# Loading and turning W1 later in the head, and giving all sums of ScalarE's products to GpSimd

**Profiler page.** One profiled execution on the slowest core, in us unless ns is written; L12 is line 12 of the kernel. 1 busy time (PEld: TensorE's weight loads), 2 busy tenths in 40 slices (PEclk: granted clock), 3 DMA queues, 4 the chain that ended last, 5 costly groups with the idle time before them and its releaser, 6 DMA issues.

```text
span 774.7 us, 12159 instructions
## 1 busy us (share of the span) xinstructions
PE 710.3 (92%) x3432; PEld 510.0 (66%) x3432; DVE 648.5 (84%) x1665; ACT 432.3 (56%) x1403; POOL 224.2 (29%) x247
## 2 busy tenths in 40 slices
PE   2778998989899999989999999899989999998977
PEld 0455666757667876656666777566766777676756
DVE  3568999999998679989998769989999769999960
ACT  2244666665665456565654546556666446666741
POOL 6761443034503116032801405212631001010100
PEclk9998999999999999999999999999999999999989
DMA  6420000000000000000000000000000000000000
GB/s 207 151 67 2 4 2 4 0 3 4 4 1 4 3 2 4 1 4 1 7 2 1 7 1 5 3 0 3 6 2 1 1 1 2 0 2 1 0 1 0
DMA packets 7819, 9.96 MB, mean 13 GB/s; under 512 B 3915, under 2 KB 6715, under 8 KB 7366
## 3 DMA queue, kind: packets, MB, share of 16 engines
q1 hardware_dynamic: 2630, 7.86, 2.9%
q0 software_dynamic: 5120, 1.29, 2.1%
HBM read 9.13 MB, written 0.00 MB: 12 GB/s over the span
## 4 chain that ended last, share of the span: by engine, by line
PE 59%; DVE 24%; issue 10%; POOL 5%; ACT 1%; DMA 0%; DVEq 0%; SPq 0%; ACTq 0%; POOLq 0%
PE x_ps L673 11%; DVE sums L564 11%; PE v_ps L648 7%; PE v_ps L649 6%; PE v_ps L650 6%; PE a_ps L648 5%; PE a_ps L649 5%; PE a_ps L650 5%; PE s_ps L699 5%; PE s_ps L780 4%; POOL e_first L299 2%; POOL e_sb L317 2%; DVE sums L510 2%; DVE scaled L502 2%; PE pair_ps L757 2%
## 5 line engine op out<-in xcount | busy, mean ns | idle before, releaser
L441 ACT ACTIVATE scaled<-a_ps,x0c 128x128 f32<-128x128 f32 x1216 | 349.6, 369 | 288.3 <-PE a_ps L650 287.3
L564 DVE SCALAR_TENSOR_TENSOR sums<-v_ps,x0c,sums 128x128 f32<-128x128 f32 x1024 | 286.3, 339 | 64.0 <-PE v_ps L650 63.3
L648 PE MATMUL v_ps<-w_hi,x_hi 128*128 128x512 f32 x320 | 188.7, 590 | 17.2 <-DVE sums L564 16.7
L317 POOL DMA_INDIRECT e_sb<-in_tables,ids_now x140 | 149.6, 1069 | 40.5 <-issue 38.8
L333 POOL TENSOR_TENSOR diag_sb<-x0c,eye_sb 128x320 f32<-128x320 f32 x64 | 51.6, 809 | 375.5 <-PE s_ps L780 375.1
L673 PE MATMUL x_ps<-z_sb,w_sb 117*128 117x512 f32 (+1 forms) x210 | 111.5, 612 | 19.9 <-DVE e_parts L462 10.4
L649 PE MATMUL v_ps<-w_lo,x_hi 128*128 128x512 f32 x320 | 127.2, 397 | 0.0
L650 PE MATMUL v_ps<-w_hi,x_lo 128*128 128x512 f32 x320 | 127.1, 397 | 0.0
L648 PE MATMUL a_ps<-w_hi,x_hi 128*128 128x512 f32 (+1 forms) x320 | 123.8, 387 | 0.0
L649 PE MATMUL a_ps<-w_lo,x_hi 128*128 128x512 f32 (+1 forms) x320 | 123.3, 385 | 0.0
L650 PE MATMUL a_ps<-w_hi,x_lo 128*128 128x512 f32 (+1 forms) x320 | 122.9, 384 | 0.0
(11 more groups left out here) (78 smaller groups left out, 634.5 us busy)
## 6 DMA issues: line engine op xcount, KB each, us to landing
w_sb<-in_w SPq DMA_DIRECT2D x1, 2496.0 KB
e_sb<-in_tables,ids_now POOLq DMA_INDIRECT x140
s_sb<-in_w SPq DMA_DIRECT2D x2, 1024.0 KB, 5.7
wt_sb<-in_wt SPq DMA_DIRECT2D x1, 768.0 KB
s_sb<-in_w SPq DMA_DIRECT2D x1, 512.0 KB, 9.6
wt_sb<-in_wt SPq DMA_DIRECT2D x1, 512.0 KB
w_raw<-in_w0a SPq DMA_DIRECT2D x1, 409.5 KB
w_raw<-in_w0b SPq DMA_DIRECT2D x1, 409.5 KB
```

The costliest lines, as they stand in the source:

```text
L317: pool.indirect_dma_start(out=e_sb[0:rows, i, :], out_offset=None, in_=tables, in_offset=bass.IndirectOffsetOnAxis(ap=ids_now[0:rows, 0, i ...
L441: last = nc.scalar.activation(scaled[:, s % 2, i, j, :], a_ps[n % 2][:, j * MAPS:(j + 1) * MAPS], ACT.Copy, scale=x0c[:, k % 4, s, lo + j: ...
L564: nc.vector.scalar_tensor_tensor(out=sums[:, s % 2, j, :], in0=v_ps[n % 2][:, j * MAPS:(j + 1) * MAPS], scalar=x0c[:, k % 4, s, lo + j:lo ...
L648: nc.tensor.matmul(to, high, w_high, start=True, stop=False)
```

**Starting point.**

| what | before |
|---|---|
| TensorE (PE) busy | 710.3 us, 92% |
| VectorE (DVE) busy | 648.5 us, 84% |
| ScalarE (ACT) busy | 432.3 us, 56% |
| GpSimd (POOL) busy | 224.2 us, 29% |
| chain that ended last | PE 59%, DVE 24%, issue 10%, POOL 5% |
| VectorE's tail of a tile, mean of 200 to 600 us | 1024 columns (L502) 1.23 us, 512 (L506) 0.72, 384 (L510) 0.62, 512 (L514) 0.68, 256 (L517) 0.42, 128 (L524) 0.32 |
| one 256-column add of it at 304.08 us, GpSimd's diag_sb at 303.93 to 305.62 us | 0.95 us |
| a 256-column add at 313.90 us, no GpSimd sum beside it | 0.41 us |
| GpSimd's add of 20 columns in the head (ids_now) | 0.24 us |

**Reference program.**

```python
# e: (512, 39, 16), gathered from 39 tables by ids; f0: (39*39, 128), f1 and f2: (128*39, 128)
x0 = xk = e
for W in (f0, f1, f2):
    b, f, d = x0.shape
    g = xk.shape[1]
    z = einsum('bfd,bgd->bfgd', x0, xk).reshape(b, f * g, d)
    xk = einsum('bpd,pm->bmd', z, W)
    outs.append(xk)
z = sum(concatenate(outs, axis=1), axis=-1)          # (512, 384)
h = concatenate([z, dense_ctx], axis=1)              # (512, 400)
h = maximum(h @ W_top1 + b_top1, 0)                  # 512 wide
h = maximum(h @ W_top2 + b_top2, 0)                  # 256 wide
y = h @ W_top3                                       # (512, 1)
```

**Patch.** In the head, W1's three pieces are loaded once the first gather has landed. The first piece is turned, rounded and split among the first x1 matmuls, the other two after slot -1, ahead of the first v product. The order of the 32x32 turns is changed so that consecutive ones go to different banks. In the long part VectorE's adds of `scaled` go to GpSimd: one in the tile's fifth step and three in the first three steps of the next tile. VectorE keeps `sums` (4 fields to 2), adds GpSimd's two fields in its fourth step and makes `x2t` in the fifth.

```diff
@@ -36,7 +37,8 @@
 LAST_A = A_FIELDS[-1][1] - A_FIELDS[-1][0]
 MACS = 1 + 4 * (GROUPS - 1)
 
-TAIL = 5
+POOL_SUMS = 3
+TAIL = 2
 
 
 W1_PIECES = [(0, 4), (4, 8), (8, 10)]
@@ -195,6 +197,8 @@
         a_group_done = sem("a_group_done")
         macs = sem("macs")
         scaled_ready = sem("scaled_ready")
+        pool_step = sem("pool_step")
+        pool_summed = sem("pool_summed")
         tail_step = sem("tail_step")
         x2t_ready = sem("x2t_ready")
 
@@ -222,12 +226,15 @@
 
             return not isinstance(t, int) or 0 <= 4 * t + k < CHUNKS
 
-        def slots(eng, one, first=None):
+        def slots(eng, one, first=None, second=None):
 
             one(0, -2)
             if first:
                 first()
-            for k in range(-1, PER_BT + 1):
+            one(0, -1)
+            if second:
+                second()
+            for k in range(PER_BT + 1):
                 one(0, k)
             with eng.Fori(1, B // BT - 1) as t:
                 for k in range(1, PER_BT + 1):
@@ -257,12 +264,14 @@
             sp.dma_start(sel_sb[:, 0:SEL_F], sel.bitcast(bf16)[:, 0:SEL_F]).then_inc(consts_in, 16)
             sp.dma_start(sel_sb[:, SEL_3:SEL_COLS], sel.bitcast(bf16)[:, SEL_3:SEL_COLS]).then_inc(consts_in, 16)
             sp.dma_start(eye_sb[:, :], eye_mask).then_inc(consts_in, 16)
-            for p, (lo, hi) in enumerate(W1_PIECES):
-                sp.dma_start(s_sb[:, GG * lo:GG * hi, :], w1[:, GG * lo:GG * hi, :]).then_inc(w1_in[p], 16)
             sp.dma_start(w0_raw[:, 0, :, :], w0a).then_inc(w0_in, 16)
             sp.dma_start(w0_raw[:, 1, :, :], w0b).then_inc(w0_in, 16)
             sp.dma_start(ids_sb[:, :, :], ids).then_inc(ids_in, 16)
             sp.dma_start(table_rows_sb[:, :, :], table_rows).then_inc(ids_in, 16)
+
+            sp.wait_ge(first_in[0], 16 * FQ)
+            for p, (lo, hi) in enumerate(W1_PIECES):
+                sp.dma_start(s_sb[:, GG * lo:GG * hi, :], w1[:, GG * lo:GG * hi, :]).then_inc(w1_in[p], 16)
             sp.wait_ge(first_in[1], 16 * FQ)
             sp.dma_start(w2_sb[:, :, :], w2).then_inc(late_in, 16)
             sp.dma_start(wt1_sb[:, :, :], wt1).then_inc(late_in, 16)
@@ -317,6 +326,31 @@
                     pool.indirect_dma_start(
                         out=e_sb[0:rows, i, :], out_offset=None, in_=tables,
                         in_offset=bass.IndirectOffsetOnAxis(ap=ids_now[0:rows, 0, i:i + 1], axis=0)).then_inc(e_in, 16)
+
+            def sum_scaled(t, k, h):
+
+                s, i = h // GROUPS, h % GROUPS
+                if i == GROUPS - 1 and exists(t, k):
+
+                    pool.wait_ge(scaled_ready, HALVES * 4 * t + HALVES * k + h)
+                    part = scaled[:, s % 2, :, :, :]
+                    nc.gpsimd.tensor_tensor(part[:, 0:2, :, :], part[:, 0:2, :, :], part[:, 2:4, :, :],
+                                            ALU.add).then_inc(pool_step, 1)
+                before = (k, s - 1) if s > 0 else (k - 1, SUBS - 1)
+                if i < POOL_SUMS and exists(t, before[0]) and (exists(t, k) or s == 0):
+                    tile = tile_of(t, before[0], before[1])
+                    part = scaled[:, before[1] % 2, :, :, :]
+                    pool.wait_ge(pool_step, POOL_SUMS * tile + i + 1)
+                    if i == 0:
+                        nc.gpsimd.tensor_tensor(part[:, 0, :, :], part[:, 0, :, :], part[:, 1, :, :],
+                                                ALU.add).then_inc(pool_step, 1)
+                    if i == 1:
+                        pool.wait_ge(scaled_ready, GROUPS * tile + GROUPS)
+                        nc.gpsimd.tensor_tensor(part[:, 0, 0:LAST_A, :], part[:, 0, 0:LAST_A, :],
+                                                part[:, GROUPS - 1, 0:LAST_A, :], ALU.add).then_inc(pool_step, 1)
+                    if i == 2:
+                        nc.gpsimd.tensor_tensor(part[:, 0, 0:2, :], part[:, 0, 0:2, :], part[:, 0, 2:4, :],
+                                                ALU.add).then_inc(pool_summed, 1)
 
             def slot(t, k):
                 diag_at, copy_at = s_at(k)
@@ -335,6 +369,7 @@
                             x0c[:, (k - 1) % 4, s:s + 1, :].broadcast_to([128, SB, F0 + 1]),
                             mask.rearrange("p (b a) -> p b a", a=1).broadcast_to([128, SB, F0 + 1]),
                             ALU.mult).then_inc(diag_ready, 1)
+                    sum_scaled(t, k, h)
                     if k % 2 == 1 and h == GATHER_AT + 1 and exists(t, k + 3):
 
                         nc.gpsimd.tensor_tensor(pace[:, :, :], table_rows_sb[:, :, :], table_rows_sb[:, :, :],
@@ -364,8 +399,6 @@
                                          w1_banks[r][:, 0:(hi - lo) * MAPS].rearrange("p (i m) -> p i m", m=MAPS),
                                          ACT.Copy).then_inc(w1_hi_ready, 1)
 
-            round_w1(0)
-            round_w1(1)
             turn_out(0)
 
             def slot(t, k):
@@ -443,7 +476,11 @@
                                                         scale=x0c[:, k % 4, s, lo + j:lo + j + 1])
                         last.then_inc(scaled_ready, 1)
 
-            slots(act, slot, lambda: round_w1(2))
+            def rest_of_w1():
+                round_w1(1)
+                round_w1(2)
+
+            slots(act, slot, lambda: round_w1(0), rest_of_w1)
 
         @block.vector
         def _(dve):
@@ -485,8 +522,6 @@
                                             w1_hi[:, 4 * lo + r:4 * hi:4, :].bitcast(fp32),
                                             ALU.subtract).then_inc(w1_lo_ready, 1)
 
-            low_w1(0)
-            low_w1(1)
             dve.wait_ge(pads_ready, 4)
             split_first(0)
             dve.wait_ge(w0_in, 32)
@@ -498,26 +533,16 @@
                 tile = tile_of(t, k, s)
                 part, acc = scaled[:, s % 2, :, :, :], sums[:, s % 2, :, :]
                 if step == 0:
-                    dve.wait_ge(scaled_ready, GROUPS * tile + 4)
-                    nc.vector.tensor_tensor(part[:, 0:2, :, :], part[:, 0:2, :, :], part[:, 2:4, :, :],
-                                            ALU.add).then_inc(tail_step, 1)
-                if step == 1:
-                    dve.wait_ge(tail_step, TAIL * tile + 1)
-                    nc.vector.tensor_tensor(part[:, 0, :, :], part[:, 0, :, :], part[:, 1, :, :],
-                                            ALU.add).then_inc(tail_step, 1)
-                    dve.wait_ge(scaled_ready, GROUPS * tile + GROUPS)
                     dve.wait_ge(macs, mac_count(tile, GROUPS - 1, 3))
-                    nc.vector.tensor_tensor(acc[:, 0:LAST_A, :], acc[:, 0:LAST_A, :],
-                                            part[:, GROUPS - 1, 0:LAST_A, :], ALU.add).then_inc(tail_step, 1)
-                if step == 2:
-                    dve.wait_ge(tail_step, TAIL * tile + 3)
-                    nc.vector.tensor_tensor(acc, acc, part[:, 0, :, :], ALU.add).then_inc(tail_step, 1)
-                if step == 3:
-                    dve.wait_ge(tail_step, TAIL * tile + 4)
                     nc.vector.tensor_tensor(acc[:, 0:2, :], acc[:, 0:2, :], acc[:, 2:4, :],
                                             ALU.add).then_inc(tail_step, 1)
+                if step == 3:
+                    dve.wait_ge(tail_step, TAIL * tile + 1)
+                    dve.wait_ge(pool_summed, tile + 1)
+                    nc.vector.tensor_tensor(acc[:, 0:2, :], acc[:, 0:2, :], part[:, 0, 0:2, :],
+                                            ALU.add).then_inc(tail_step, 1)
                 if step == 4:
-                    dve.wait_ge(tail_step, TAIL * tile + 5)
+                    dve.wait_ge(tail_step, TAIL * tile + 2)
                     if not isinstance(t, int) or 4 * t + k >= 2:
 
                         dve.wait_ge(s_done, tile - 2 * SUBS + 1)
@@ -585,10 +610,14 @@
                     dve.wait_ge(pair_done, i + 1)
                     nc.vector.tensor_tensor(z_first[0:rows, i, :], first_banks[i % 2][0:rows, :],
                                             a_sb[0:rows, :], ALU.mult).then_inc(z0_ready, 1)
+                low_w1(0)
                 split_first(1)
+
+            def rest_of_w1():
+                low_w1(1)
                 low_w1(2)
 
-            slots(dve, slot, first_pairs)
+            slots(dve, slot, first_pairs, rest_of_w1)
 
         @block.tensor
         def _(pe):
@@ -610,22 +639,25 @@
 
             def turn_w1(p):
 
+
+
+
                 lo, hi = W1_PIECES[p]
                 pe.wait_ge(w1_in[p], 16)
                 raw = s_sb[:, GG * lo:GG * hi, :].rearrange("p (i j) m -> p i j m", j=GG)
-                for r in range(4):
-                    if p > 0:
-                        pe.wait_ge(w1_lo_ready, 4 * (p - 1) + r + 1)
-                    rows = slice(32 * r, 32 * r + 32)
-                    for j in range(GG):
+                for n in range(GG):
+                    for r in range(4):
+                        if p > 0 and n == 0:
+
```

(21 more changed lines are left out.)

**Effect.** Change in run time: +9.0%.

The kernel with the change takes 848.88 us, the median of 8 runs (845.62 to 851.5), against 778.52 us for the kernel before (8 runs, 777.24 to 779.65). The ratio is 1.0904, with a 95% interval of 1.0881 to 1.0926: it is 9% slower. The span in the trace grew from 774.7 to 844.6 us.

A forecast was written before the change was run, and what follows sets the result against it. TensorE was taken to set the pace of the long middle, though not alone, held up partly by VectorE. 778.7 - 45 (VectorE freed) + 24 (GpSimd in gathering chunks) + 3 (head) + 1 (last sum) = 762 us, range 744 to 783.

The forecast's parts named there:

- That GpSimd would only matter by its sum of work: Gathering chunks: 42 us of GpSimd work against TensorE's 36 us, partly absorbed by VectorE's slack; 4 us for each of six, 24 us.
- The size of the adds: GpSimd's four adds in each tile: 2.2, 1.2, 0.95 and 0.7 us, 5.0 us a tile, at about 1.95 ns a column.
- The gain: Long middle: VectorE does 2.8 us less a tile and hardly ever holds TensorE up; at most 45 us to win.
- The slower rival: GpSimd's and VectorE's SBUF adds slow each other, sums take 7 us a tile, gathering chunks become GpSimd-bound: 788 us; slower overall 0.21.
- The head: Late W1 moves the first v product from 36.5 to about 43 us; a 4.35 us wait hides part, 2 to 3 us left.
- The end: At the kernel's end, GpSimd's longer last sum costs about 1 us.

**Why the prediction was wrong.**

The prediction was 762 us, faster by 2%; measured were 848.9 us, slower by 9%.

**The main cause.** The change puts four adds, 5.46 us a tile together, into GpSimd's queue, which already held the gathers and the products `diag_sb` and works them off in the program's order. `diag_sb` had been ready 12.4 us ahead of TensorE's use (median); now it stands behind adds that cannot start until ScalarE has scaled the current tile, and behind the gathers between them, and is ready 0.1 us ahead. GpSimd's last sum for VectorE comes late as well. TensorE idled 53.5 us for `diag_sb` (1.6 us before). Made ahead in four buffers, with nothing else changed, the kernel took 812.1 instead of 848.9 us. With one gather in 20, the others left out, it took 797.6 us, and with both edits 767.7 us, 1.4% under the kernel before. With all instructions in place and each of GpSimd's adds on an eighth of its columns it took 748.7 us. So the loss needs the adds' length, and it is gone when `diag_sb` and the gathers are out of the adds' way.

**That GpSimd would only matter by its sum of work.** This is the step that failed. The prediction added up GpSimd's work in 17 steps of a gathering chunk (42 us against TensorE's 36 us), let VectorE's slack absorb a part, and charged 4 us for each of six chunks, 24 us, and 1 us at the end. Between the short adds and the full ones lie 100 us. It listed the 0.8 us of `diag_sb` among this work and never asked who waits for it. The trace before had the sign: GpSimd idled 375.1 us at `diag_sb` waiting for TensorE, so it ran ahead of TensorE, and that lead is lost as soon as something that waits for the current tile is put in front. In the six slots in which most gathers stand, each with 13 of a pair's 20, the kernel lost 24.4 us net, where the charge of 4 us less 2.8 us of gain a chunk would give 7 us. In the six slots after them, with the other 7 gathers, it lost 30.5 us (slots 8 and 12 alone 7.8 us each, from 44.8 to 52.6 us), where the prediction charged nothing. The sums left GpSimd 66% busy: a share far from full does not mean that its results come in time.

**The size of the adds.** 5.0 us a tile was predicted, from a slope between two GpSimd operations, and 5.46 us measured. The error is 0.5 us in a tile and does not change the sign. From the 256- and the 1024-column add the slope is (2.384 - 0.739) / 768 = 2.14 ns a column. The Trainium skill, GPSIMD Engine Reference, section 3.1 Elementwise — side-by-side cycle accounting, gives about 2.6 cycles an element for two inputs, from which, at the 1.2 GHz that it uses, an estimate of 2.17 ns follows; the trace agrees.

**The gain.** At most 45 us was expected from freeing VectorE, from waits of TensorE on VectorE and gaps in the profile, and the sum took this bound in full. With GpSimd's adds cut to an eighth, the whole kernel gained 29 us; without the 4 to 5 us of the late W1 that would be 33 to 34 us, about a quarter less. Of the 2.8 us a tile that were to leave VectorE only (648.5 - 565.8) / 64 = 1.3 us of busy time did, mainly because its 256-column add grew by 1.0 us.

**The slower rival.** The strongest way to a slower kernel was put as adds of GpSimd and VectorE that slow each other, with 788 us. The effect exists: VectorE's add of two SBUF operands waited for GpSimd's to end, 1.42 us instead of 0.44 us over the span. It is not the main cause. Leaving the add out brought 6 to 7 us (841.5 us), and 10 to 11 us where `diag_sb` was made ahead (801.4 us). GpSimd's own adds were not slower for it: 2.39 us for 1024 columns after the change and 2.39 us with VectorE's add left out. So the sums took 5.46 us a tile and not the 7 us of this rival.

**The head.** 2 to 3 us were charged for the late W1. With W1 in its old place and the sums of the change the kernel took 844.05 instead of 848.88 us, so it is 4.8 us, or 4.2 us against the kernels before that ran beside them. The first v product came at 48.2 us, not at the 43 us estimated: two rounds of turning, rounding and splitting stood on the way, each waiting for the one before. The idle 4.35 us further on did hide a part, as said: the first v product was 11.65 us later, but the end of that slot's first layer (VectorE's `x1_lo`) only 5.8 us.

**The end.** 1 us was charged for the last sum. From the last `x1_lo` to the end it was 9.9 us: 3.7 us up to the last `x2t`, then 6.2 us. TensorE waits 6.37 us, until 811.10 us, for a `diag_sb` that stands behind the last tile's four adds; it is the first of the last chunk's four. So all four s_ps products of that chunk come at the very end, one every 2.3 us from 811.10 to 818.02 us, with the last `x2t` at 811.36 us, where before only one came after it. With `diag_sb` made ahead it is one again, and the stretch from the last `x2t` to the end falls from 33.2 to 25.3 us. TensorE's mean granted clock over the last 33 us is 0.76 in the changed kernel, and 0.82 over the last 27 us before; how much of the difference is the clock was not separated.

**What stays open.** The 19 us between the kernel with `diag_sb` ahead and one gather in 20 and the kernel with short adds are not divided between VectorE's hold-up and the later hand-over of the sums. What the kernel before would gain from fewer gathers was not run, so the 51 us that the gathers were worth after the change need not all be the price of their meeting the adds. How much of them is GpSimd's load, and how much the place of the gathers between add and `diag_sb`, was not separated either.

**What to carry to other kernels.**

Before work is moved to an engine with idle time, list what the others already wait for from it, and how far ahead it runs; a long idle time that ends on a consumer shows a lead, and that lead is lost if the new work in front waits for the present tile. Put results that need nothing new ahead of work that waits, with as many buffers as that takes: here two more buffers and an earlier place were worth 37 us of 70. Then count the new work's latency from its input to its reader, gathers between included, and not only the busy time.

**What the runs showed of the hardware that was not expected.**

VectorE's 256-column add with two SBUF operands ended only after the GpSimd sum or product beside it. Timeline of the changed kernel, GpSimd and VectorE:

```profile
334.72 2.39 POOL L337 TENSOR_TENSOR scaled<-scaled 128x1024 f32<-128x1024 f32 x1
...
334.92 2.48 DVE L537 TENSOR_TENSOR sums<-sums 128x256 f32<-128x256 f32 x1
337.32 0.68 DVE L578 TENSOR_TENSOR sums<-v_ps,x0c 128x512 f32<-128x512 f32 x1
```

VectorE's add starts 0.2 us after GpSimd's and ends 0.3 us after it; alone it took 0.41 us before the change. Cut to 32 columns it still lasted 1.18 us in the mean (0.18 us at the least), so it waits for GpSimd's whole instruction. In the changed kernel 62 of the 64 ended 0.3 us after an add of GpSimd, and the two with no add or `diag_sb` beside them took 0.42 and 0.45 us. The wait can be longer than one instruction: one of 3.82 us, from 150.31 us, lasted over an add, a `diag_sb` and the next add of GpSimd, which followed each other at once. The profile shows such a VectorE as busy, not as idle. VectorE's products from PSUM were not held: 342 ns each after the change and 339 ns before. The Trainium skill, SBUF — State Buffer, section SBUF: two separate sides, says that the shared port pair is an exclusive lock for the whole instruction, against VectorE operations with two SBUF inputs too; the trace agrees for the case in which GpSimd's instruction came first.
